# Sandwich block on eight cores: wo loaded later in attention, and FFN work moved between TensorE, ScalarE, VectorE and GpSimd

### What does this kernel compute?

```python
# x: (8, 2048, 1024) f32, 16 heads of 64, hidden width 4096
x = x + layernorm(attn(layernorm(x)))     # banded attention: |query - key| <= 128
x = x + layernorm(ffn(layernorm(x)))

def act_quant(x):
    scale = 127.0 / clip(max(abs(x), axis=-1, keepdims=True), 1e-5)
    return clip(round(x * scale), -128, 127) / scale
def weight_quant(w):
    scale = 1.0 / clip(mean(abs(w)), 1e-5)
    return clip(round(w * scale), -1, 1) / scale

def ffn(x, w1, conv_w, conv_b, w2):
    h = act_quant(x) @ weight_quant(w1).T         # 1024 -> 4096
    h = depthwise_conv(h, conv_w, width=3) + conv_b   # along the sequence
    h = silu(h)
    return act_quant(h) @ weight_quant(w2).T      # 4096 -> 1024
```

### What was edited?

- The load of wo goes to the end of GpSimd's queue of loads, and its two halves wait for attention steps 88 and 98 (of 128).
- From slice 2 on, TensorE convolves one chunk in four in place of one in two; ScalarE and VectorE convolve the others. ScalarE's silu of such a chunk is issued once over five are pending.
- The conversion of the scaled groups from int16 to bf16 goes from VectorE to ScalarE. Five of the eight stand before the first evacuation of the next slice, three after its first three evacuations.
- The output rows: VectorE now computes only the bias and the factor; ScalarE writes scaled rows from PSUM, GpSimd adds the residual. In the middle slices VectorE does its part for the first row group ahead of the scaling.
- In TensorE's stream, the transposes and the broadcast for the scale stand six chunks later in the second matmul.

```diff
--- before.py
+++ after.py
@@ -511,12 +511,13 @@
             e.memset(VP[:, :], 0.0).then_inc(s_vones, 1)
             wqk_load(2)
             e.wait_ge(s_vmm, 32)
+            for p in range(3, NP):
+                wqk_load(p)
             for i in range(2):
+                e.wait_ge(s_av, 88 + 10 * i)
                 e.dma_start(out=wvs.ap().rearrange("p (i c) -> p i c", i=NC)[:, 4 * i:4 * i + 4, :],
                             in_=dw["wo"].rearrange("(i p) c -> p i c", p=128)[:, 4 * i:4 * i + 4, :]
                             ).then_inc(s_wo, 16)
-            for p in range(3, NP):
-                wqk_load(p)
             e.wait_ge(s_wo, 32)
 
         @blk.vector
@@ -973,10 +974,10 @@
     s_w2ld = sems("s_w2ld", 4)
     s_w2r, s_w2t, s_xhl = sem("s_w2r"), sem("s_w2t"), sem("s_xhl")
     (s_amm, s_aev, s_cmm, s_silu, s_amx, s_vtr, s_dgr, s_bc, s_sxB, s_hi, s_h2q, s_mm2,
-     s_pmst, s_vae, s_rsq, s_x2n, s_x4) = (sem(n) for n in (
+     s_pmst, s_vae, s_rsq, s_nb, s_x4) = (sem(n) for n in (
          "s_amm", "s_aev", "s_cmm", "s_silu", "s_amx", "s_vtr", "s_dgr", "s_bc", "s_sxB",
-         "s_hi", "s_h2q", "s_mm2", "s_pmst", "s_vae", "s_rsq", "s_x2n", "s_x4"))
-    s_cvd = sem("s_cvd")
+         "s_hi", "s_h2q", "s_mm2", "s_pmst", "s_vae", "s_rsq", "s_nb", "s_x4"))
+    s_cvd, s_y4 = sem("s_cvd"), sem("s_y4")
 
     Hpnc = Hs.ap().rearrange("p (c n) -> p n c", c=HCH)
     NCK = NS * HCH
@@ -987,7 +988,7 @@
 
 
     def on_pe(n):
-        return n < 2 * HCH or n % 2 == 0
+        return n < 2 * HCH or n % 4 == 0
 
     pe_count = list(itertools.accumulate(int(on_pe(n)) for n in range(NCK)))
 
@@ -1000,7 +1001,7 @@
                 order.append(("S", h - 2))
             if not on_pe(s * HCH + h):
                 todo.append(h)
-            if h >= 8 and h % 2 == 1 and todo:
+            if len(todo) > 5:
                 order.append(("S", todo.pop(0)))
         for h in (HCH - 2, HCH - 1):
             if on_pe(s * HCH + h):
@@ -1036,14 +1037,14 @@
                 for i in range(2):
                     t = sm * 2 + i
                     if sm >= 1:
-                        e.wait_ge(s_x4, 4 * sm - 2 + 2 * i)
+                        e.wait_ge(s_x4, 2 * sm - 1 + i)
                     e.dma_start(out=x2re[i][:, :], in_=dx2[t * 128:(t + 1) * 128, :]
                                 ).then_inc(s_x2l[i], 16)
 
             def out_store(sm):
                 for i in range(2):
                     t = sm * 2 + i
-                    e.wait_ge(s_x4, 2 * t + 2)
+                    e.wait_ge(s_x4, t + 1)
                     e.dma_start(out=dout[t * 128:(t + 1) * 128, :], in_=x4b[i][:, :]
                                 ).then_inc(s_out[i], 16)
 
@@ -1112,7 +1113,7 @@
                     e.wait_ge(s_w2t, h + 1)
                 for ofs in range(2):
                     if h == 0 and sm >= 1:
-                        e.wait_ge(s_x4, 4 * (sm - 1) + i * 2 + ofs + 1)
+                        e.wait_ge(s_y4, 4 * (sm - 1) + i * 2 + ofs + 1)
                     ins = e.matmul(
                         pM[i * 2 + ofs][:, :],
                         H2q[sm % 2][:, h * TS + i * 128:h * TS + (i + 1) * 128],
@@ -1139,9 +1140,9 @@
                     for i in range(2):
                         for h in range(HCH):
                             mm2_chunk(s - 1, i, h)
-                            if i == 0 and h == 31:
+                            if i == 1 and h == 6:
                                 scale_transposes(s)
-                            if i == 1 and h == 8:
+                            if i == 1 and h == 14:
                                 scale_broadcast(s)
             for i in range(2):
                 for h in range(HCH):
@@ -1170,12 +1171,42 @@
                 e.activation(out=hx, in_=pC[:, 0:TS] if on_pe(n) else hx, func=AF.Silu,
                              bias=cbs[:, h:h + 1], scale=mwc[:, 0:1]).then_inc(s_silu, 1)
 
+            def quant_cast(g):
+                e.wait_ge(s_hi, g + 1)
+                if g >= 16:
+                    e.wait_ge(s_mm2, 2 * (g // 8 - 1))
+                e.copy(H2q[(g // 8) % 2][:, (g % 8) * 4 * TS:(g % 8 + 1) * 4 * TS],
+                       Hi[g % 3][:, :]).then_inc(s_h2q, 1)
+
+            def row_norm(sm, i):
+                e.wait_ge(s_nb, 2 * sm + i + 1)
+                if sm >= 1:
+                    e.wait_ge(s_out[i], 16 * sm)
+                for ofs in range(2):
+                    e.activation(out=x4b[i][:, ofs * 512:(ofs + 1) * 512], in_=pM[i * 2 + ofs][:, :],
+                                 func=AF.Identity, bias=nbn[:, i:i + 1], scale=rrn[:, i:i + 1]
+                                 ).then_inc(s_y4, 1)
+
             for s in range(NS):
+                if s >= 1:
+                    for g in range(8 * s - 8, 8 * s - 3):
+                        quant_cast(g)
                 for kind, h in act_order(s):
                     if kind == "A":
                         a_evac(s * HCH + h)
+                        if s >= 1 and h < 3:
+                            quant_cast(8 * s - 3 + h)
+                        if s >= 2 and h == 7:
+                            row_norm(s - 2, 1)
                     else:
                         silu(s * HCH + h)
+                if s >= 1:
+                    row_norm(s - 1, 0)
+            for g in range(8 * NS - 8, 8 * NS):
+                quant_cast(g)
+            row_norm(NS - 2, 1)
+            row_norm(NS - 1, 0)
+            row_norm(NS - 1, 1)
 
         @blk.gpsimd
         def _(e):
@@ -1199,15 +1230,24 @@
                 e.tensor_tensor(rsq[:, i:i + 1], vae[:, i:i + 1], mhalf[:, i:i + 1], ALU.pow
                                 ).then_inc(s_rsq, 1)
 
+            def row_add(sm, i):
+                e.wait_ge(s_y4, 4 * sm + 2 * i + 2)
+                e.wait_ge(s_x2l[i], 16 * (sm + 1))
+                e.tensor_tensor(x4b[i][:, :], x4b[i][:, :], x2re[i][:, :], ALU.add).then_inc(s_x4, 1)
+
             for s in range(NS):
                 if s >= 1:
                     row_power(s - 1, 0)
+                    row_add(s - 1, 0)
                 if s + 2 < NS:
                     halo_cols(s + 2)
                 if s >= 1:
                     row_power(s - 1, 1)
+                    row_add(s - 1, 1)
             row_power(NS - 1, 0)
+            row_add(NS - 1, 0)
             row_power(NS - 1, 1)
+            row_add(NS - 1, 1)
 
         @blk.vector
         def _(e):
@@ -1230,22 +1270,11 @@
                                 scalar1=sg2[sm % 3][:, i:i + 1], scalar2=EPS, op0=ALU.mult,
                                 op1=ALU.add).then_inc(s_vae, 1)
 
-            def row_out(sm, i):
+            def row_bias(sm, i):
                 e.wait_ge(s_rsq, 2 * sm + i + 1)
                 ownwait(e.tensor_tensor(rrn[:, i:i + 1], rsq[:, i:i + 1], sg[sm % 3][:, i:i + 1], ALU.mult))
-                ownwait(e.tensor_scalar(out=nbn[:, i:i + 1], in0=ag4[:, 2 * i:2 * i + 1], scalar1=-1.0,
-                                        scalar2=rrn[:, i:i + 1], op0=ALU.mult, op1=ALU.mult))
-                e.wait_ge(s_x2l[i], 16 * (sm + 1))
-                e.tensor_scalar(out=x2re[i][:, :], in0=x2re[i][:, :], scalar1=nbn[:, i:i + 1],
-                                scalar2=None, op0=ALU.add).then_inc(s_x2n, 1)
-                e.wait_ge(s_x2n, 2 * sm + i + 1)
-                if sm >= 1:
-                    e.wait_ge(s_out[i], 16 * sm)
-                for ofs in range(2):
-                    e.scalar_tensor_tensor(
-                        out=x4b[i][:, ofs * 512:(ofs + 1) * 512], in0=pM[i * 2 + ofs][:, :],
-                        scalar=rrn[:, i:i + 1], in1=x2re[i][:, ofs * 512:(ofs + 1) * 512],
-                        op0=ALU.mult, op1=ALU.add).then_inc(s_x4, 1)
+                e.tensor_scalar(out=nbn[:, i:i + 1], in0=ag4[:, 2 * i:2 * i + 1], scalar1=-1.0,
+                                scalar2=rrn[:, i:i + 1], op0=ALU.mult, op1=ALU.mult).then_inc(s_nb, 1)
 
             def conv(n):
                 h = n % HCH
@@ -1255,13 +1284,6 @@
                                                in1=hx, op0=ALU.mult, op1=ALU.add))
                 e.scalar_tensor_tensor(out=hx, in0=Ab[n % RA][:, 2:2 + TS], scalar=tap(2, h),
                                        in1=hx, op0=ALU.mult, op1=ALU.add).then_inc(s_cvd, 1)
-
-            def quant_round(g):
-                e.wait_ge(s_hi, g + 1)
-                if g >= 16:
-                    e.wait_ge(s_mm2, 2 * (g // 8 - 1))
-                e.tensor_copy(H2q[(g // 8) % 2][:, (g % 8) * 4 * TS:(g % 8 + 1) * 4 * TS],
-                              Hi[g % 3][:, :]).then_inc(s_h2q, 1)
 
             def quant_scale(g):
                 if g >= 3:
@@ -1301,11 +1323,11 @@
                     row_stats(s - 2, 1)
                 for k, n in enumerate(convs):
                     conv(n)
-                    if k == 5:
-                        row_out(s - 2, 1)
-                    if n % HCH == 15:
+                    if k == 2:
+                        row_bias(s - 2, 1)
```

(14 more changed lines are left out.)

### What did one profiled run look like?

How to read it: one execution, slowest core, us unless ns; L and a number is a source line. 1 busy time by engine, 2 the same in 40 slices (tenths; PEclk the granted TensorE clock), 3 DMA queues, 4 the chain that set the end, 5 groups by cost and what they waited for, 6 DMA issues and landing times.

```text
span 1066.8 us, 20832 instructions; the slowest of 8 cores (1053.2 to 1066.8 us)
## 1 busy us (share of the span) xinstructions
PE 918.3 (86%) x6324; PEld 549.9 (52%) x6324; DVE 772.9 (72%) x1347; ACT 553.8 (52%) x1127; POOL 129.3 (12%) x154
## 2 busy tenths in 40 slices
PE   2898539999999876764497999999999999999986
PEld 1444215555556332321375757758485775848532
DVE  4864227888886477776587959979797997979763
ACT  1234338878889356655474625729083562908300
POOL 3320000000000266555000000000000000000000
PEclk9899759999999888887698999999999999999988
DMA  9963798899982437445562620202020020102021
GB/s 201 261 159 98 182 242 234 249 257 250 263 255 68 141 107 216 147 141 161 216 216 80 218 60 21 80 16 74 12 80 21 21 80 20 62 1 80 2 79 40
DMA packets 61358, 136.33 MB, mean 128 GB/s; under 512 B 21954, under 2 KB 28354, under 8 KB 61252
## 3 DMA queue, kind: packets, MB, share of 16 engines
q1 hardware_dynamic: 55668, 126.52, 38.3%
q0 software_dynamic: 5584, 8.49, 5.5%
HBM read 118.31 MB, written 25.17 MB: 134 GB/s over the span
## 4 chain that ended last, share of the span: by engine, by line
PE 48%; DVE 1%; issue 1%; ACT 0%; DVEq 0%; POOLq 0%; POOL 0%; ACTq 0%
PE pA L1079 22%; PE pM L1116 20%; PE pC L1094 6%; PE pC L1105 0%; DVE apar L1294 0%; DVE Hi L1269 0%; ACT Hs L1170 0%; DVE x2re L1239 0%; DVE x4b L1245 0%; DVE H2q L1263 0%; DVE st L1226 0%; PE pC L1100 0%; PE pC L1101 0%; DVE sxB L1344 0%; DVEq L1024 0%
## 5 line engine op out<-in xcount | busy, mean ns | idle before, releaser
L1079 PE MATMUL pA<-x3w,w1r 128*128 128x258 bf16 x2048 | 260.0, 277 | 4.2 <-POOL x3w L1193 4.2
L1116 PE MATMUL pM<-B2all,H2q 128*128 128x512 fp8e4 x1024 | 227.5, 382 | 5.2 <-DVE x4b L1245 5.1
L1079 PEld LDWEIGHTS pA<-x3w,w1r 128*128 128x128 fp8e4 x2048 | 200.3, 98 | 37.6 <-issue 4.4
L1116 PEld LDWEIGHTS pM<-B2all,H2q 128*128 128x128 bf16 x1024 | 100.7, 98 | 124.9 <-issue 9.4
L465 ACT ACTIVATE Ex<-pS,negC 128x384 bf16<-128x384 f32 (+1 forms) x256 | 129.1, 568 | 30.5 <-PE pS L359 30.4
L1157 ACT CAST Ab<-pA 128x258 bf16<-128x258 f32 x256 | 94.7, 373 | 93.4 <-PE pA L1079 85.7
L1294 DVE TENSOR_REDUCE apar<-Hs 128x256 f32<-128x2048 f32 x32 | 117.5, 3671 | 10.4 <-ACT Hs L1170 9.4
L1160 ACT ACTIVATE Hs<-pA,cws 128x256 f32<-128x256 f32 x96 | 46.0, 479 | 109.7 <-DVE Hi L1269 109.7
L1170 ACT ACTIVATE Hs<-pC,cbs,mwc 128x256 f32<-128x256 f32 x160 | 91.5, 572 | 15.8 <-DVE Hi L1269 9.2
L818 PE MATMUL po<-wvs,aT 128*128 128x512 bf16 x256 | 75.4, 448 | 12.8 <-ACT aT L835 12.8
L1094 PE MATMUL pC<-Ab,diag 128*128 128x256 bf16 x480 | 79.2, 274 | 1.1 <-DVE sxB L1344 0.7
(11 more groups left out here) (137 smaller groups left out, 1238.4 us busy)
## 6 DMA issues: line engine op xcount, KB each, us to landing
wst<-w1t SPq DMA_DIRECT2D x64, 512.0 KB, 6.1
wst<-w2t SPq DMA_DIRECT2D x32, 512.0 KB, 5.9
xin<-x SPq DMA_DIRECT2D x16, 512.0 KB, 8.5
xre<-x SPq DMA_DIRECT2D x16, 512.0 KB, 4.8
x2sp<-x2f SPq DMA_DIRECT2D x16, 512.0 KB, 5.4
x2re<-w2t SPq DMA_DIRECT2D x16, 512.0 KB, 5.0
x4b<-w2t SPq DMA_DIRECT2D x16, 512.0 KB, 5.0
x2re<-x2sp SPq DMA_DIRECT2D x16, 512.0 KB, 4.9
```

The source lines that it names most:

```text
L1079: ins = e.matmul(pA[n % 3][:, 0:258], w1r[:, d * DH + h * 128:d * DH + (h + 1) * 128], x3w[s % 2][:, d * 260 + 1:d * 260 + 259], start=(d ...
L1116: ins = e.matmul(pM[i * 2 + ofs][:, :], H2q[sm % 2][:, h * TS + i * 128:h * TS + (i + 1) * 128], w2r[:, h * D + ofs * 512:h * D + (ofs + 1 ...
```

### How fast was the old version?

| | |
|---|---|
| median of 3 runs | 1069.17 us (1066.3 to 1070.08) |
| profiled execution | 1068.44 us, span of its slowest core 1066.8 us |
| PE (TensorE matmul) busy | 918.3 us, 86% |
| DVE (VectorE) busy | 772.9 us, 72% |
| ACT (ScalarE) busy | 553.8 us, 52% |
| POOL (GpSimd) busy | 129.3 us, 12% |
| mean granted TensorE clock, eight cores | 0.934 to 0.942 of full speed |

### What did the forecast say?

TensorE was taken to bound slices 2 to 7 (62.15 us each without a wait), with ScalarE the trouble. The terms -8 + 10 + 9 - 3.5 gave +7.5, about 1077 us, range 1060 to 1091.

### What happened to the run time?

Change in run time: +2.2%.

The changed kernel takes 1091.99 us (median of 4 runs) against 1067.79 us before: ratio 1.022, interval 1.020 to 1.0239. It is slower by 24 us. Every ratio and median here leaves out executions in which one die of the chip was granted a lower clock. The profiled execution has a span of 1089.6 us on its slowest core, 22.8 us more than before.

What follows compares the result with a forecast made beforehand.

Steps and rivals of the forecast that it cites:

- the right side: Whole kernel: slower than before, given a chance of 0.59; faster by over 0.5% had 0.27, within 0.5% had 0.14.
- the start of attention: Before the first scores: moving the wo load brings the last w1 piece 12 us earlier, may cost 4 later; net -8.
- slices 2 to 7: FFN: TensorE saves 2.6 us a slice but stalls 4.3 us for ScalarE; +1.7 net, +10 over six slices.
- slice 1: FFN slice 1: casts now stand ahead of its evacuations, so convolution 33 starts about 9 us later; +9.
- the end: Kernel end: the second matmul's 5.1 us wait for x4b goes and the tail grows by 1.6 us; -3.5.
- keep its load: VectorE in slices 2 to 7: conversions and row writes go, convolutions come, so its load stays.
- ScalarE as the bottleneck: Slices 2 to 7: ScalarE's rate, eight casts of 1.15 us and a 1.5 us row write stall TensorE 4.3 us a slice.
- The rate: Slices 2 to 7: with three VectorE-convolved chunks in four, ScalarE needs about 4.1 us for four chunks, TensorE 3.9.

Runs made afterwards that it cites:

- control: Kernel after with GpSimd's first add held until the scaling ends and ScalarE's row write moved from chunk 7 to chunk 14: 1083.21 us, ratio 1.0131.

### Why was the prediction wrong?

The forecast was 1077 us, with a range of 1060 to 1091; it came to 1091.99, the right side but out of the range. By the profiles of the two kernels the change costs 22.8 us, where 7.5 were forecast. That sum had four terms: the start of attention (-8), slices 2 to 7 (+10), slice 1 (+9) and the end (-3.5). The profiles give -4.8, +25.6, +8.8 and -6.9. The term of slices 2 to 7 is off by 15.6 us, as much as the whole forecast (15.3); the errors of the first and the last term, +3.2 and -3.4, cancel by luck.

**The main cause** is that ScalarE's new queue and GpSimd's new add stand between the end of one slice and the first evacuations of the next, in six slices that TensorE had filled without a wait. (A cast is the conversion of scaled values from int16 to bf16; an evacuation is ScalarE's copy of a chunk out of PSUM, without which TensorE can't go on.) These slices grew from 61.9 to 66.2 us, 25.6 us in all, although TensorE has 2.6 us less to do in each. With GpSimd's add made to wait for the end of the scaling, and nothing else changed but the start of the small copies behind it, the kernel took 1081.08 us and these slices 63.9 us: the add's place costs 13.8 us in the six slices and 10.9 us in the time. With ScalarE's casts cut to an eighth as well (seven eighths of the conversion left out; beside a control with the same order), they took 62.4 us against 64.2 and the kernel 1072.21 against 1083.21: another 11 us. What is left stands 0.5 us above before, with TensorE's 2.6 us less of work not gained. The clock is not the cause: in slice 3 it was granted in full in all three kernels, and the slice took 62.2 us before, 66.3 after and 64.1 with the add behind the scaling.

**The step that failed** is the term of slices 2 to 7, where VectorE was said to keep its load, since conversions and row writes go and convolutions come. That counted VectorE's own work. GpSimd's two new adds in each slice stand nowhere in the sum: they were put at nothing, without a reason. The first of them reads and writes SBUF, as the scaling does, and the two did not run side by side: eight scalings took 11.3 us with the add among them and 9.2 us with the add behind them, and the longest single one 3.38 us instead of 1.21. That one started under the add and ended 1.1 us after it. As the casts wait for the scalings and the evacuations for the casts, the 2.1 us reach TensorE whole in each slice (its first wait was 3.17 us with the add there and 1.04 without). It works in the other direction too: a copy of eight columns by GpSimd, 0.22 us before, took 1.21 us while VectorE scaled. The Trainium skill, SBUF — State Buffer, "Who interferes with whom", gives the rule: a VectorE instruction with two SBUF inputs contends with a GpSimd instruction that reads SBUF, because the ports that the two engines share are "an exclusive lock". The traces here agree: the scaling has two SBUF inputs, and it gained no ground while the add ran.

Two things of the same place stay untested. The transposes that start the scaling stand 3.0 us later than before. In slices 2 to 5 VectorE's maxima, for which they wait, were ready 2.0 to 2.5 us ahead of them, so an earlier place was open, and it might have hidden part of these waits. And GpSimd's second add of a slice also met VectorE: a convolution step took 1.33 us beside it, where its neighbours took 0.48. No run moved either.

**ScalarE as the bottleneck was right, in kind and size.** The forecast put TensorE's stalls from casts, row write and rate at 4.3 us a slice, a net 1.7 after the 2.6 us saved, 10 us in all. With the add out of the way, six slices took 383.3 us against 371.5 before: +2.0 a slice, 11.8 in all. The rate was read as 4.1 us for four chunks against TensorE's 3.9; the trace after has 4.1, and 3.9 where ScalarE kept up. That is why the new share of three chunks in four brings so little: with one chunk in two on TensorE again the slices took 66.9 us against 66.2, so 0.7 us of the 2.6 came through (1.0 where the granted clock was alike). One size was off: a cast takes 1.04 us and not 1.15, which was read from an instruction that scales by a column. The Trainium skill, ScalarE: Activation LUTs, "What ACT_TABLE_LOAD costs", has the difference: 186 ns + 0.833 ns a column with immediate operands, and some 93 ns more for each operand that is itself a column. By that rule 1024 columns take 1039 ns (estimate from the page). The casts' 1039 to 1069 ns agree, and so does the difference to the scaled instruction, 1148 ns.

**Slice 1 was right.** The casts ahead of its evacuations were to cost 9 us; they cost 8.8. With the casts back on VectorE all of it came back: the stretch took 65.5 us in place of 74.5. TensorE's wait there was 8.1 us, and still 7.3 with the casts at an eighth of their length: they wait for VectorE, so their place is the cost. TensorE was also granted half its clock (0.50) for the first 18 us of the stretch, where before it was 9 us.

**The attention was overrated.** Moving the load of wo was to give 8 us net. The wait before the first scores fell from 29.5 to 19.0 us. But the later load shares the DMA engines with the end of the weight stream (busy share 0.99 to 1.02 from 300 to 330 us, and 0.55 to 0.85 before), VectorE then waits for pieces of the weights (5.7 us) and TensorE for VectorE (7.1 us), and the granted clock was 0.62 from 330 to 340 us, after ten microseconds in which TensorE was busy for 4.7. 4.8 us were left on the slowest core of the profiled run, which is within the scatter of that stretch: seven kernels with the same code there took 568.4 to 578.5 us for it. With this part alone the kernel had a ratio of 0.999 (0.9963 to 1.0017), so as a gain of the whole it isn't shown at all.

**The end was underrated.** The second matmul's 5.1 us wait for the output rows of the slice before went, as forecast, and the stretch from the last scale on became 6.9 us shorter, where 3.5 were forecast. The rest is the clock, which the sum left out: before, the last 128 matmuls followed that wait at a mean granted clock of 0.90 (0.50 at first) and took 30.8 us; after, with no wait and a clock of 1.00, the 162 matmuls at that place took 35.1 us, which is 27.8 for 128, so 3.0 less. Behind the last matmul the end grew by 1.4 us, where 1.6 were forecast.

### What carries over to other kernels?

An idle engine is not a free place for work: ask which ports it shares, and what of the critical chain runs at the moment it would start. Where an engine works in program order, price a new instruction by what stands behind it in the queue; work put ahead of the first evacuation of a stage can cost its full wait, even with the engine half idle (8.1 us in slice 1 here, with ScalarE busy 59% of the time). And before taking work off the busiest engine, set the rate of the engine that gets it beside the rate it must keep up with: at 4.1 us against 3.9, with ScalarE's casts and row write beside them, most of a saving of 2.6 us in each slice was lost.

### What did the runs show of the hardware?

Three things were not expected. Putting the casts back on VectorE made the kernel slower still (1104.58 us), as ScalarE then came early to a row write whose bias was late (it stood for 6.25 us in slice 5) and TensorE waited 6.9 to 7.2 us in each of six slices: in a chain of queues with fixed order, a faster part can lengthen the whole.

A wait of TensorE costs more than itself. After the 6.92 us wait in that kernel the granted clock was 0.56 for 6.6 us, and the first matmuls of four chunks took 6.26 us in place of 3.74. In the kernel after it was 0.50 for 4 us after a wait of 3.17 us, while after a wait of 2.56 us in slice 3 it stayed at 1.00.

And ScalarE's recorded durations grow while it is behind. The silu of an earlier chunk, the copy of a chunk and its scaled copy, at two places in one slice of the kernel after:

```profile
868.99 0.64 ACT L1171 ACTIVATE Hs<-Hs,cbs,mwc 128x256 f32<-128x256 f32 x1
869.49 0.41 ACT L1158 CAST Ab<-pA 128x258 bf16<-128x258 f32 x1
869.74 0.53 ACT L1161 ACTIVATE Hs<-pA,cws 128x256 f32<-128x256 f32 x1
...
890.85 0.94 ACT L1171 ACTIVATE Hs<-Hs,cbs,mwc 128x256 f32<-128x256 f32 x1
891.34 0.72 ACT L1158 CAST Ab<-pA 128x258 bf16<-128x258 f32 x1
891.59 0.84 ACT L1161 ACTIVATE Hs<-pA,cws 128x256 f32<-128x256 f32 x1
```

From start to start these three are 0.50 and 0.25 us apart at 869 us, and 0.49 and 0.25 us apart at 891 us, while the recorded durations grew by 0.3 us. The busy time of the group of all 256 copies grew so from 94.7 to 109.9 us in the page, for the same work. Where an engine is behind, its rate is to be taken from the starts.
